# The last turn of a pipelined transformer kernel, written apart and cut into column and token parts

### What is the reference?

```python
def attn_layer(x, Wqkv, qs, ksc, Wo):            # 16 heads of 64
    q, k, v = jnp.split(x @ Wqkv, 3, -1)         # split into heads
    q = l2norm(q) * qs
    k = l2norm(k) * ksc
    q = q * cos * scale + rotate_half(q) * sin * scale
    k = k * cos * inv + rotate_half(k) * sin * inv
    return local_attention(q, k, v) @ Wo         # windows of 32, each sees itself and the one before

def ffn_layer(x, g, bln, W1, b1, W2, b2):
    xn = (x - mu) / jnp.sqrt(var + 1e-05) * g + bln
    a, gate = jnp.split(xn @ W1 + b1, 2, -1)     # 341 features each
    return a * jax.nn.gelu(gate, approximate=False) @ W2 + b2

xn = _layernorm(x)
y = xn
for i in range(6):
    y = attn_layer(shift_tokens(y), Wqkv[i], q_scale[i], k_scale[i], Wo[i]) + y
    y = ffn_layer(shift_tokens(y), ln_g[i], ln_b[i], W1[i], b1[i], W2[i], b2[i]) + y
return x + attention_over_heads(xn) + y
```

### What does the change do?

All turns but the last keep their lists. The last turn gets its own on TensorE, ScalarE and VectorE. The joint product is made in three column parts (tiles 0 and 1, tile 2, tile 3), each in a bank of its own, the first one half ahead of the last weighing steps; each has its own addition. Shift, layer norm, feed-forward, the back transpose and the store of the last sequence go in two token parts of two tiles, with the parts' steps interleaved. The first three sequences are summed, transposed, added to the input and stored before the second part of the joint product; the input's load starts once tile 2 of the last unit is scored. The sum with `accT` of the last sequence moves ahead of the feed-forward. The Gelu table is asked for after the first shift.

```diff
+
+JOINT_PARTS = ((0, 2), (2, 3), (3, 4))
+END_PARTS = ((0, 2), (2, 4))
...
-        def run_turns(turn):
-
-            for v in range(-1, UNITS + 1):
+        def run_turns(turn, last):
+
+            for v in range(-1, UNITS):
                 turn(Turn(v))
+            last(Turn(UNITS))
...
-            run_turns(turn)
-
-            sp.wait_ge(S["x_done"], B + L * B)
+            run_turns(turn, turn)
+
+            sp.wait_ge(S["sc_full"], UNITS * TILES - 1)
             sp.dma_start(ytok, x.rearrange("b (n p) d -> p (b n) d", p=P)).then_inc(S["x_loaded"], 16)
-            for b in range(B):
+            for b in range(B - 1):
                 sp.wait_ge(S["y_ready"], b + 1)
                 sp.dma_start(out[b].rearrange("(n p) d -> p n d", p=P), ytok[:, b * TILES:(b + 1) * TILES, :]).then_inc(S["y_stored"], 16)
-            sp.wait_ge(S["y_stored"], 16 * B)
+            for i, (t0, t1) in enumerate(END_PARTS):
+                sp.wait_ge(S["y_ready"], B + i)
+                sp.dma_start(out[B - 1].rearrange("(n p) d -> p n d", p=P)[:, t0:t1, :],
+                             ytok[:, (B - 1) * TILES + t0:(B - 1) * TILES + t1, :]).then_inc(S["y_stored"], 16)
+            sp.wait_ge(S["y_stored"], 16 * (B + 1))
...
-            run_turns(turn)
-            pe.wait_ge(S["sum_ready"], 1)
-            for b in range(B):
-                for t in range(TILES):
-                    last = tr(ps[:, b, t * P:(t + 1) * P], xT[:, b * T + t * P:b * T + (t + 1) * P], ident)
-                last.then_inc(S["fin_full"], 1)
+            def end_joint(k, j, n0, n1):
+
+                t0, t1 = JOINT_PARTS[j]
+                if n0 == 0:
+                    pe.wait_ge(S["prod_ready"], UNITS * TILES * 4)
+                    if j == 2:
+                        pe.wait_ge(S["y_ready"], 3)
+                for n in range(n0, n1):
+                    e, p = n // PAIRS, n % PAIRS
+                    if p == 0:
+                        ring_emptied(pe, k, "y", t1 - 1 - TILES, e, e + 2)
+                    last = mm(ps[:, j, 0:(t1 - t0) * P], mh[:, e, p, :], yT[:, e, p, t0 * P:t1 * P], start=(n == 0), stop=(n == 2 * PAIRS - 1))
+                if n1 == 2 * PAIRS:
+                    last.then_inc(S["end_attn"], 1)
+
+            def end_transpose(bank, source, tiles, signal):
+
+                for i, t in enumerate(range(*tiles)):
+                    last = tr(ps[:, bank, i * P:(i + 1) * P], source(t), ident)
+                last.then_inc(S[signal], 1)
+
+            def end_batch(b):
+
+                pe.wait_ge(S["sum_ready"], 1)
+                pe.wait_ge(S["sc_used"], UNITS * TILES)
+                end_transpose((6, 7, 2)[b], lambda t: xT[:, b * T + t * P:b * T + (t + 1) * P], (0, TILES), "fin_full")
+
...
+            def end_widen(k, i, q0, q1):
+
+                t0, t1 = END_PARTS[i]
+                pe.wait_ge(S["end_affine"], i + 1)
+                for q in range(q0, q1):
+                    n = i * 2 * FC + q
+                    if n < 3:
+                        ring_emptied(pe, k, "y", -1, 0, 1, 2, 3)
+                    elif n < 5:
+                        pe.wait_ge(S["y_ready"], n - 2)
+                    else:
+                        old, c = (n - 5) // (2 * FC), (n - 5) % (2 * FC)
+                        pe.wait_ge(S["end_gated" if c % 2 else "end_gelu"], old * FC + c // 2 + 1)
+                    c = q // 2
+                    m = P if c < FC - 1 else FREM
+                    c0 = (0 if q % 2 else F) + c * P
+                    mm(ps[0:m, 3 + n % 5, 0:(t1 - t0) * P], w1_s[:, c0:c0 + m], xnT[:, t0 * P:t1 * P],
+                       start=True, stop=True).then_inc(S["end_wide"], 1)
+
+            def end_narrow(i):
+
+                t0, t1 = END_PARTS[i]
+                for c in range(FC):
+                    m = P if c < FC - 1 else FREM
+                    pe.wait_ge(S["end_gated"], i * FC + c + 1)
+                    last = mm(ps[:, i, 0:(t1 - t0) * P], w2_s[0:m, c, :], hT[0:m, c, t0 * P:t1 * P], start=(c == 0), stop=(c == FC - 1))
+                last.then_inc(S["end_out"], 1)
+
...
+            def last(k):
+                end_joint(k, 0, 0, 8)
+                weigh_tokens(k, -2, 0, 2)
+                weigh_tokens(k, -2, 2, 4)
+                probs_to_keys(k, -1, 0, 2)
+                end_joint(k, 0, 8, 16)
+                weigh_tokens(k, -1, 0, 2)
+                weigh_tokens(k, -1, 2, 4)
+                for b in range(B - 1):
+                    end_batch(b)
+                end_joint(k, 1, 0, 16)
+                end_tokens(0)
+                end_joint(k, 2, 0, 12)
+                end_normed(0)
+                end_joint(k, 2, 12, 16)
+                end_widen(k, 0, 0, 3)
+                end_tokens(1)
+                end_widen(k, 0, 3, 6)
+                end_normed(1)
+                end_narrow(0)
+                end_widen(k, 1, 0, 6)
+                end_output(0)
+                end_narrow(1)
+                end_output(1)
+
+            run_turns(turn, last)
...
+            def end_shift(i):
+
+                act.wait_ge(S["end_x1"], (1, 3)[i])
+                t0, t1 = END_PARTS[i]
+                c0, c1 = t0 * P, t1 * P
+                fn(xsf[0:64, c0:c1], x1[0:64, c0:c1], ACT.Copy)
+                fn(xsf[64:P, max(c0, 1):c1], x1[64:P, max(c0, 1) - 1:c1 - 1], ACT.Copy).then_inc(S["end_xsf"], 1)
+
...
+            def last(k):
+                exps(k, -1)
+                weighed(k, -2, 0, 4)
+                probs(k, -1, 0, 2)
+                weighed(k, -1, 0, 4)
+                end_shift(0)
+                fn(spare[:, 2:3], consts[:, 0:1], ACT.Gelu)
+                end_tokens(0)
+                end_normed(0)
+                end_shift(1)
+                end_gates(0, 0)
+                end_gates(0, 1)
+                end_tokens(1)
+                end_gates(0, 2)
+                end_normed(1)
+                end_gates(1, 0)
+                end_gates(1, 1)
+                end_gates(1, 2)
+
+            run_turns(turn, last)
...
-            run_turns(turn)
-
-
-            dve.wait_ge(S["x_done"], B + L * B)
-            dve.wait_ge(S["acc_done"], B * TILES)
-            v.tensor_tensor(xT[:, :], xT[:, :], accT[:, :], ALU.add).then_inc(S["sum_ready"], 1)
-            for b in range(B):
-                dve.wait_ge(S["fin_full"], b + 1)
+            def sum_batches():
+
+                dve.wait_ge(S["x_done"], B + L * B - 1)
+                dve.wait_ge(S["acc_done"], B * TILES)
+                v.tensor_tensor(xT[:, 0:(B - 1) * T], xT[:, 0:(B - 1) * T], accT[:, 0:(B - 1) * T], ALU.add).then_inc(S["sum_ready"], 1)
+
+            def end_middle(j):
+
+                t0, t1 = JOINT_PARTS[j]
+                c0 = (B - 1) * T
+                dve.wait_ge(S["end_attn"], j + 1)
+                v.tensor_tensor(x1[:, t0 * P:t1 * P], ps[:, j, 0:(t1 - t0) * P], xT[:, c0 + t0 * P:c0 + t1 * P], ALU.add).then_inc(S["end_x1"], 1)
+
+            def end_sum(i):
+
+                t0, t1 = END_PARTS[i]
+                c0 = (B - 1) * T
+                dve.wait_ge(S["end_x1"], (1, 3)[i])
+                acc = accT[:, c0 + t0 * P:c0 + t1 * P]
+                v.tensor_tensor(acc, acc, x1[:, t0 * P:t1 * P], ALU.add).then_inc(S["end_acc"], 1)
+
+            def end_stats(i):
+
+                t0, t1 = END_PARTS[i]
+                dve.wait_ge(S["end_copied"], i + 1)
+                step = Steps(S["ln_chain"], (UNITS - 1 + i) * LN_STEPS)
+                token_stats(step, lambda n: xn[:, t0 + n, :], t1 - t0, st6[:, t0:t1, :], mv[:, t0:t1, :], lss[:, t0:t1])
+
...
+            def end_finish(i):
+
+                t0, t1 = END_PARTS[i]
+                c0 = (B - 1) * T
+                dve.wait_ge(S["end_out"], i + 1)
+                dve.wait_ge(S["end_acc"], i + 1)
+                v.scalar_tensor_tensor(out=xT[:, c0 + t0 * P:c0 + t1 * P], in0=ps[:, i, 0:(t1 - t0) * P], scalar=fv[:, V_B2:V_B2 + 1],
+                                       in1=accT[:, c0 + t0 * P:c0 + t1 * P], op0=ALU.add, op1=ALU.add).then_inc(S["end_fin"], 1)
+
+            def end_output(n, bank, t0, t1):
+
+                dve.wait_ge(S["fin_full"], n + 1)
                 dve.wait_ge(S["x_loaded"], 32)
-                tok = ytok[:, b * TILES:(b + 1) * TILES, :].rearrange("p n d -> p (n d)")
-                v.tensor_tensor(tok, ps[:, b, :], tok, ALU.add).then_inc(S["y_ready"], 1)
+                tok = ytok[:, t0:t1, :].rearrange("p n d -> p (n d)")
+                v.tensor_tensor(tok, ps[:, bank, 0:(t1 - t0) * P], tok, ALU.add).then_inc(S["y_ready"], 1)
+
+            def last(k):
+                sum_batches()
+                end_middle(0)
+                end_sum(0)
+                for b, bank in enumerate((6, 7, 2)):
+                    end_output(b, bank, b * TILES, (b + 1) * TILES)
+                end_middle(1)
+                end_stats(0)
+                end_norm(0, 0, 8)
+                end_middle(2)
+                end_stats(1)
+                end_norm(1, 0, 4)
```

(93 more changed lines are left out.)

### What does the profiler show before the change?

How to read it: one execution, slowest core, us unless ns; L and a number is a source line. 1 busy time by engine, 2 the same in 40 slices (tenths; PEclk the granted TensorE clock), 3 DMA queues, 4 the chain that set the end, 5 groups by cost and what they waited for, 6 DMA issues and landing times.

```text
span 1723.6 us, 45905 instructions
## 1 busy us (share of the span) xinstructions
PE 1624.1 (94%) x18944; PEld 943.6 (55%) x18944; DVE 1503.6 (87%) x3017; ACT 1050.1 (61%) x1816; POOL 1154.1 (67%) x544
## 2 busy tenths in 40 slices
PE   2789999999999999999999999999999999999985
PEld 1555555565555555655555555556555555555552
DVE  5799999999999999999989999999788787798742
ACT  1556566576575665765756657557567566576551
POOL 1687877867777768678766787687566665665620
PEclk8899999999999999999999999999999999999988
DMA  4210101111101011011020110111110100101101
GB/s 119 50 23 4 25 6 48 25 40 25 25 2 50 18 43 31 2 25 25 29 50 17 23 26 2 53 25 39 25 25 2 50 14 13 38 4 23 25 2 49
DMA packets 74511, 48.31 MB, mean 28 GB/s; under 512 B 5920, under 2 KB 71616, under 8 KB 73536
## 3 DMA queue, kind: packets, MB, share of 16 engines
q1 hardware_dynamic: 74304, 45.38, 10.7%
HBM read 19.93 MB, written 1.05 MB: 12 GB/s over the span
## 4 chain that ended last, share of the span: by engine, by line
PE 74%; DVE 15%; POOL 4%; issue 4%; DMA 1%; ACT 1%; POOLq 0%; DVEq 0%; SPq 0%
PE banks L493 18%; PE banks L393 16%; PE banks L478 9%; PE banks L416 8%; PE banks L545 8%; PE banks L446 5%; PE banks L462 4%; PE banks L557 4%; DVE sm L1052 2%; DVE ss L1016 2%; DVE negm L1042 2%; POOL rot L1261 2%; DVE ms L1009 1%; DVE prob_sum L1062 1%; PE banks L440 1%
## 5 line engine op out<-in xcount | busy, mean ns | idle before, releaser
L1271 POOL TENSOR_TENSOR rot<-rot,ny 128x1024 f32<-128x1024 f32 x192 | 365.4, 1905 | 315.8 <-DVE ny L872 308.9
L1261 POOL TENSOR_TENSOR rot<-rot,ms 128x1024 f32<-128x1024 f32 x192 | 454.3, 2368 | 15.8 <-DVE ms L1009 15.7
L393 PE MATMUL banks<-wqk,xsa 128*128 128x512 f32 x768 | 403.1, 618 | 16.0 <-DMA wqk<-in_wqks 13.8
L493 PE MATMUL banks<-yT,mh 128*128 128x512 f32 x768 | 347.4, 596 | 0.0
L690 ACT ACTIVATE sq<-banks 128x512 f32<-128x512 f32 x384 | 226.5, 598 | 129.0 <-PE banks L393 127.3
L735 ACT ACTIVATE yT<-banks 128x512 f32<-128x512 f32 x384 | 215.3, 594 | 145.4 <-PE banks L478 143.8
L1007 DVE TENSOR_TENSOR rot<-banks,tab 128x512 f32<-128x512 f32 x384 | 259.7, 676 | 27.1 <-ACT sq L690 26.7
L1281 POOL TENSOR_TENSOR pn<-sm,rinv 128x1024 f32<-128x1024 f32 x96 | 182.8, 1904 | 126.0 <-DVE rinv L1069 125.9
L1009 DVE TENSOR_TENSOR ms<-banks,tab 128x512 f32<-128x512 f32 x384 | 261.9, 682 | 0.3 <-POOL rot L1261 0.2
L416 PEld LDWEIGHTS banks<-consts,rot 128*128 128x128 f32 x1536 | 181.0, 142 | 130.1 <-issue 84.0
L1016 DVE TENSOR_REDUCE ss<-sq 128x16 f32<-128x1024 f32 x192 | 231.9, 1211 | 18.0 <-ACT sq L690 18.0
(11 more groups left out here) (110 smaller groups left out, 1950.5 us busy)
## 6 DMA issues: line engine op xcount, KB each, us to landing
x_win<-x_tok SPq DMA_DIRECT2D x144, 128.0 KB, 2.6
wqk<-in_wqks SPq DMA_DIRECT2D x6, 1024.0 KB, 5.5
wv_s<-in_wvt SPq DMA_DIRECT2D x6, 512.0 KB, 4.3
wo_s<-in_wo SPq DMA_DIRECT2D x6, 512.0 KB, 5.5
x_win<-x_tok SPq DMA_DIRECT2D x48, 64.0 KB, 2.1
x_win<-x_tok SPq DMA_DIRECT2D x48, 48.0 KB, 2.1
w_s<-in_w SPq DMA_DIRECT2D x6, 341.0 KB, 3.1
w_s<-in_w SPq DMA_DIRECT2D x6, 192.0 KB, 3.0
```

The costliest lines, as they stand in the source:

```text
L393: mm(ps[:, (g * 4 + n) % 3, :], xsa[:, c:c + P], wqk[:, n * 512:(n + 1) * 512], start=True, stop=True).then_inc(S["qk_full"], 1)
L493: last = mm(ps[:, 7, :], mh[:, e, p, :], yT[:, e, p, :], start=(n == 0), stop=(n == 2 * PAIRS - 1))
L1261: g.tensor_tensor(rot[:, off % 2, heads, :], rot[:, off % 2, heads, :], ms[:, heads, :], ALU.add).then_inc(S["join_done"], 1)
L1271: g.tensor_tensor(rot[:, off % 2, heads, :], rot[:, off % 2, heads, :], ny[:, off % 2, heads].unsqueeze(2).to_broadcast([P, H, E]), ALU.mu ...
```

### How fast was the old version?

| what | before |
|---|---|
| time, median of 3 runs | 1729.28 us |
| the profiled execution's own time | 1725.37 us |
| its span | 1723.6 us |
| TensorE matmuls busy | 1624.1 us (94%) |
| VectorE busy | 1503.6 us (87%) |
| ScalarE busy | 1050.1 us (61%) |
| GpSimd busy | 1154.1 us (67%) |
| share of the chain that ended last | PE 74%, DVE 15%, POOL 4%, issue 4% |
| one of the four stores, 256 KB, issue to landing | 2.8 us |
| TensorE busy, us 1640 to 1660 | 19.07 of 20 |
| TensorE busy, us 1690 to 1699 | 1.77 of 9 |

### What happened to the run time?

The kernel now needs 1.3% less time.

The changed kernel takes 1704.7 us (median of four runs, 1703.27 to 1705.96) against 1728.59 of before (four runs, 1725.4 to 1729.67): 23.9 us less, ratio 0.9869 with a 95% interval of 0.9855 to 0.9883. 1711 was forecast.

The account below looks back on a forecast made before the run. TensorE was taken to bound the steady turns, which stay unchanged; the change acts in the last 60 us. Terms 8 + 6 + 3.4 + 3 - 3 gave 17 to 18 off 1729.3: predicted 1711 us, between 1704 and 1717.

Parts of the forecast that it names:

- 8 us from the tail: After the last feed-forward sum: 12.7 us of loading, adding, transposing and storing shrink to an estimated 4.5, minus 8.
- 6 us from the layer norm stage: Stage 1689.9 to 1699.55: first half's norm runs under joint product, second's about 5.5 under 2.6 of widening; minus 6.
- 3.4 for the eight matmuls in the first hole: Before 1669, TensorE idles 3.3 of 9 us; half of the joint product's first part fills this, minus 3.4.
- 3 us for the clock at the front: After 1669 TensorE ran at half clock (0.50); a busier engine should keep more of its clock, minus 3.
- nothing is won there in the feed-forward: Second half's widening and narrowing can run at half clock after the second norm's gap, as widening did before; no gain.
- the costs at 3: Costs subtracted from the gains: 1.5 for 64 narrow records with weight loads, 1.5 for twelve early transposes.
- 1.5 for the narrow matmuls: Joint product: 64 records of two parts at 0.123 against 0.107 each, with their weight loads, plus 1.5.
- 1.5 for twelve early transposes: Twelve transposes standing before the joint product's second part cost plus 1.5.
- The strongest way to the other side: Smaller pieces hold joint product and feed-forward at half clock: 26 us grow by about 18, about 1731; slower got 0.02.

### Why was the prediction right, and which of its terms were off?

The kernel became 23.9 us faster (1728.59 to 1704.7, ratio 0.9869, interval 0.9855 to 0.9883), and the profiled span 22.1 us shorter, all behind the last unit's scores. The main cause is that the last turn lost work and waits that nothing covered, and the half clock behind the waits. The three sizes come from setting the old kernel, the old kernel with its gaps filled by unused matmuls, and the changed kernel side by side (one execution each; in another order of steps they would be cut a little differently):

- 9.5 us: what follows the last feed-forward addition fell from 12.7 to 3.2 us, since the input's load (6.32), the sum over all tokens (2.29) and most of the transposes, additions and stores were done before.
- About 7.1 us: TensorE kept its full clock. In the kernel before it ran at 0.50 in two places, behind the hole at 1660 to 1669 and behind the layer norm. With nothing but 22 unused matmuls (fillers) put into these gaps, the old kernel's last stretch fell from 63.9 to 56.8 us. The changed kernel's trace shows 1.00 from the start of that stretch up to its last matmul.
- 5.5 us: the order of the work at full clock. From the start of the transposes of tile 2's probabilities the old kernel with filled gaps reaches the end of the joint product (the 16 matmuls by the joint matrix) after 26.2 us and the changed one after 26.4. So the half of the joint product's first part in the first hole (3.46) no more than pays for the new costs, and the gain lies behind, in the layer norm and feed-forward of two overlapping halves (17.9 against 12.3). With that half of the first part put back behind the hole the stretch grew by 8.5: 3.46 of work, 2.2 of half clock behind the hole, and 2.9 behind the second norm, where the clock also falls in a kernel whose hole is filled. With the first norm put behind the whole joint product it grew by 6.7: 3.6 for the length of the third part, 1.4 at the widening behind the norm, and 1.7 of half clock at a place that this edit does not touch.

Point by point:

- The prediction took 8 us from the tail, with 4.5 for the new one. Right in its mechanism, 1.5 too small: the new tail is 3.2, as a 128 KB store lands 1.8 us after its issue where the 256 KB stores took 2.8. With the tail alone in the old kernel it was 4.9.
- It took 6 us from the layer norm stage, with 3 to 4 left exposed. At full clock the old kernel with fillers needs 17.9 from the end of the joint product to the last feed-forward addition (1691.10 to 1709.04), the changed kernel 12.3: 5.6. TensorE idles 2.71 before the second half's normed transposes and 0.89 before the first half's. Right.
- It took 3.4 for the eight matmuls in the first hole; they take 3.46. Right.
- It took 3 us for the clock at the front and said that nothing is won there in the feed-forward, since the second half would run at half clock behind its gap. This is the term that failed: fillers in the first hole gave 4.2 (the old weighing alone fell from 4.80 to 2.91), fillers in the norm's gaps another 2.9, and the changed kernel ran its second feed-forward at 1.00 in the profiled run. The mechanism it feared does occur: with VectorE's moved addition held back behind the division, the clock fell behind the same gap and cost 1.7. The terms add up to 17.4 against 22.1 of span; of the 4.7 missing 4.1 are the clock and 1.5 the tail, and the norm and the costs take about 1 back.
- It priced the costs at 3: 1.5 for the narrow matmuls and 1.5 for twelve early transposes. The transposes took 1.46. For the narrow matmuls its own figures, 0.123 and 0.107 over 64 records, give 1.0 and not 1.5; they took 0.112 each (3.57 for 32), so 7.1 for 64 where 0.107 gives 6.8: 0.3. What it did not see are two other costs. The first half's two groups of transposes and the wait of 0.89 between them stand inside the joint product's third part. And the moved sum on VectorE runs beside GpSimd's division, on which the last tile waits, and stretches it from 1.90 to 3.29. With the sum held back until the division was done it took 1.90 again, and the chain was 1.4 ahead until the second norm. All costs together were about 3.6 (26.4 against 26.2 us to the end of the joint product, although 3.46 were saved), so the 3 came out near by errors that cancel.
- The strongest way to the other side, half clock through the whole end because of smaller pieces, did not happen. The pieces ran nearly back to back at 1.00.

The Trainium skill, page "TensorE: Matmul & The Clock Gate", section "Part 1: The HAM clock gate", says that throttled is the default state and activity releases it. The trace agrees: unused matmuls in the holes kept the clock at 1.00 and saved 7.1 us.

That 1704.7 lies inside the range of 1704 to 1717 is in part luck: the range left 7 us below the forecast, and with the clock's term mis-sized the kernel used 6.3 of them. What stays open is how much of the clock's share a single run of the changed kernel gets; see the last section.

### What carries over to other kernels?

The last turn of a pipeline is worth a list of its own: what a steady turn hides (the input's load, finished sequences, a norm) stands bare there, and cutting the last unit into parts lets one part's norm run under another's matmuls. Fill TensorE's holes with real work from later on the chain; here a filled hole paid twice, by its length and by the clock behind it. Finished work moved up costs too: with the tail alone put into the old kernel, 7.8 us came off its end and 3.2 were lost ahead of it. When an addition is moved to an idle time of VectorE, look at what GpSimd does there, above all if the chain waits for it.

### What did the runs show of the hardware that was not expected?

The same gap costs the clock in one run and not in another. In the changed kernel and in the one with the addition held back, TensorE is busy for 1.29 of the 4 us from 1688 to 1692 in both; afterwards the clock is 1.00 in the first (from 1692 to 1694, and up to the last matmul) and 0.50 in the second:

```profile
1688.00:1692.00 4.00, 1.29 (x7) 0.66 (x5) 2.98 (x17) 1.06 (x3) 0.00 (x0) 1.00 0.02 4
...
1694.00:1696.00 2.00, 2.00 (x6) 1.62 (x5) 0.48 (x1) 0.46 (x1) 0.00 (x0) 0.50 0.00 0
```

Likewise a wait of 1.36 us before the last tile's transposes left the clock at 1.00 in the changed kernel, and in the one with the norm moved, with the same work ahead of it, it was followed by 0.50 from 1676 to 1678. So some 1.7 us at each of these two places come and go between runs; what decides it wasn't tried.

VectorE's addition of two operands in SBUF held GpSimd up, and was not held up itself: it took 1.70 us beside the division and 1.76 when it was put behind it. Of 96 divisions of probabilities in the changed kernel the median took 1904 ns; the longest, 3285 ns, is the one beside that addition. The kernel with the tail alone has it too (3284), and the two others that keep the addition there (3285 and 3284); in the kernel before and with the addition held back the longest is 1918 and 1917. The Trainium skill, page "SBUF — State Buffer", section "Who interferes with whom", says that a VectorE instruction with two SBUF inputs contends with a GpSimd instruction that reads SBUF. The trace agrees: the division ended 1.75 us after the addition (1668.37 against 1666.62), nearly its whole usual length.
